# Member marks read from PSUM, one norm for six tiles, and an earlier place for constants, casts and queries in a fused attention and expert kernel

## What was changed

- `chosen` becomes bf16 and goes straight to the rank matmuls, once for each of the two choices; the addition into `member` is gone. The numbers of the experts that `chosen` is compared with are copied to PSUM once (`iota_ps`). A matmul on zeros (`none`) opens the accumulation of the ranks.
- The second norm's root and Newton step are done for tiles 0 to 5 together, after the last head, interleaved with the logits of the last two tiles; the third chain before is then the second and last.
- GpSimd makes its constants right after its first DMA issues, and its first products wait for VectorE's products of head 0.
- The loads of ctx tiles 0 and 1 go to ScalarE's queue; the raw weights are loaded one step earlier, and casts and `split_lo` follow them (`split_lo` 1 after head 5, 2 after head 7, and so on, 6 after head 15). The cast of expert 7 no longer follows a root.
- VectorE makes the first queries ahead of the products of head 0. TensorE runs four more filler matmuls ahead of head 0.

```diff
-            for g in (0, 1):
-                load_tiles(X, x, s_x, g)
-                load_tiles(C, ctx, s_ctx, g)
+            load_tiles(X, x, s_x, 0)
+            load_tiles(X, x, s_x, 1)
+            load_tiles(C, ctx, s_ctx, 1)
             sp.wait_ge(s_kpd, 16)
             load_toep(0)
             load_toep(1)
-            load_tiles(C, ctx, s_ctx, 2)
+            load_raw(sp, slice(0, 1), RAW[0])
             load_toep(2)
             load_toep(3)
-            load_raw(sp, slice(0, 1), RAW[0])
+            load_tiles(C, ctx, s_ctx, 2)
+            load_raw(sp, slice(1, 2), RAW[1])
             load_tiles(C, ctx, s_ctx, 3)
-            for e in range(1, RAWS):
-                load_raw(sp, slice(e, e + 1), RAW[e])
-            load_after = {8: 3, 10: 4, 12: 5, 14: 6}
+            load_raw(sp, slice(2, 3), RAW[2])
+            load_after = {6: 3, 8: 4, 10: 5, 12: 6, 14: 7}
...
+            nc.gpsimd.memset(none[:], 0.0).then_inc(s_const, 1)
+            # the iotas, affine_select and two tensor_scalars, before in the loop at h == 4
...
-            split_after = {5: 0, 7: 1, 9: 2, 11: 3, 13: 4, 15: 5}
+            split_after = {4: 0, 5: 1, 7: 2, 9: 3, 11: 4, 13: 5, 15: 6}
             pool.wait_ge(s_kT, 1)
+            pool.wait_ge(s_kv0, 1)
...
+            act.dma_start(flt[:], ssm).then_inc(s_flt, 16)
             act.dma_start(skip_sb[:], skip.rearrange("(h a) -> h a", a=1)).then_inc(s_flt, 16)
-            act.dma_start(flt[:], ssm).then_inc(s_flt, 16)
+            for n in range(2):
+                act.dma_start(C[:, n, :], tile_rows(ctx, n)).then_inc(s_ctx[0], 16)
...
-            roots = [PAIR[0], slice(2, B), slice(0, 4), PAIR[2], PAIR[3]]
+            roots = [PAIR[0], slice(2, B), slice(0, 6), PAIR[3]]
...
-            split_hi(5)
-            wrap(14)
+            split_hi(6)
+            wrap(14, 15)
+            split_hi(7)
             take_root(2)
-            wrap(15)
-            split_hi(6)
-            normalise(0, slice(0, 4))
-            split_hi(7)
+            normalise(0, slice(0, 6))
             take_root(3)
-            normalise(1, PAIR[2])
-            take_root(4)
-            normalise(2, PAIR[3])
+            normalise(1, PAIR[3])
...
+            query(PAIR[0])
             dve.wait_ge(s_kT, 1)
             step(products(nc.vector, 0, 0))
             wrap_products(nc.vector.tensor_copy, 0).then_inc(s_kv0, 1)
-            query(PAIR[0])
             dve.wait_ge(s_route, 1)
+            dve.wait_ge(s_const, 15)
+            step(nc.vector.tensor_copy(iota_ps, iota_e[:, 0, :]))
...
-                step(tt(chosen[:, :, PAIR[g], :], iota_e[:, PAIR[g], :].unsqueeze(1).to_broadcast([P, K, 2, E]),
-                        top_e[:, PAIR[g], 0:K].rearrange("p b k -> p k b").unsqueeze(3).to_broadcast([P, K, 2, E]),
-                        ALU.is_equal))
-                tt(member[:, PAIR[g], :], chosen[:, 0, PAIR[g]], chosen[:, 1, PAIR[g]], ALU.add).then_inc(s_member, 1)
+                mark_members(g)
+            def mark_members(g):
+                tt(chosen[:, :, PAIR[g], :], iota_ps.unsqueeze(1).unsqueeze(1).to_broadcast([P, K, 2, E]),
+                   top_e[:, PAIR[g], 0:K].rearrange("p b k -> p k b").unsqueeze(3).to_broadcast([P, K, 2, E]),
+                   ALU.is_equal).then_inc(s_member, 1)
...
-            n = aggregate(PAIR[2], 1)
-            summed(H - 1)
-            settle(n)
-            variance(PAIR[2], 1)
-            for n in reciprocal_root(PAIR[2], 1, 3):
-                settle(n)
-            shifts(PAIR[2])
+            settle(aggregate(slice(0, 6), 1))
+            variance(slice(0, 6), 1)
+            ln_chain = reciprocal_root(slice(0, 6), 1, 2)
...
             transpose_c(1)
+            keep_clock(Z1[:, 1, :], CLOCK_C)
             convolve(0, 1)
...
+            nc.tensor.matmul(rank_ps.rearrange("p b e -> p (b e)"), ones[:], none[:], start=True, stop=False)
+            ranks(slice(0, 6))
```

More of the change, by code:

```diff
@@ L65, in xattn_moe_kernel @@
     SNAP = 1.5 * 2 ** 30
-    CLOCK0, CLOCK1, CLOCK2 = 6, 6, 4
+    CLOCK0, CLOCK_C, CLOCK1, CLOCK2 = 6, 4, 6, 4
     assert HD == P and G == 8 and LT == 2 and FT == 2 and B == 8 and E == 8 and NBLK == 23
@@ L139, in xattn_moe_kernel @@
         top_e = sb("top_e", [P, B, E], U32)
-        chosen = sb("chosen", [P, K, B, E])
+        chosen = sb("chosen", [P, K, B, E], BF16)
         logits = sb("logits", [P, B, E])
         q_logits = sb("q_logits", [P, B, E])
-        member = sb("member", [P, B + 1, E], BF16)
+        none = sb("none", [P, (B + 1) * E], BF16)
         gap = sb("gap", [P, B])
@@ L196, in xattn_moe_kernel @@
         q_route_ps = [T[:, :, 2 * CW:2 * CW + E] for T in X1_bank]
+        iota_ps = TA[:, 0, 2 * CW + 2 * E:2 * CW + 3 * E]
         rank_ps = TA[:, 0, 0:(B + 1) * E].rearrange("p (b e) -> p b e", e=E)
@@ L359, in _ @@
                     load_raw(sp, slice(e, e + 1), RAW[e])
-            sp.wait_ge(s_lo, E - RAWS)
-            load_raw(sp, slice(E - 1, E), RAW[E - 1])
             for g in range(NG):
@@ L390, in _, with iota @@
                     pool.dma_start(X[:, n, :], tile_rows(x, n)).then_inc(s_x[g], 16)
+            nc.gpsimd.memset(none[:], 0.0).then_inc(s_const, 1)
+            def iota(dst, pattern, base=0, rows=0):
+                nc.gpsimd.iota(dst, pattern, base=base, channel_multiplier=rows,
+                               allow_small_or_imprecise_dtypes=True).then_inc(s_const, 1)
+            iota(iota_e[:], [[0, B], [1, E]])
+            iota(iota_b[:], [[1, NBLK]])
+            iota(tri[:], [[1, E], [-1, E]])
+            iota(full[:], [[0, E], [P, T // P]])
+            iota(iota_rb[:], [[-1, P]])
+            iota(iota_bp[:], [[P, NBLK]])
+            iota(part[:], [[0, 1]], rows=1)
+            iota(tile_at[:], [[0, K], [P, B], [0, NBLK]])
+            iota(spare[:], [[P, NBLK]], base=K * T, rows=1)
+            pool.wait_ge(s_const, 12)
+            nc.gpsimd.affine_select(out=before[:], in_=ones[:], compare_op=ALU.is_gt, fill=0.0, base=0,
+                                    pattern=[[1, P]], channel_multiplier=-1).then_inc(s_const, 1)
+            nc.gpsimd.tensor_scalar(tri[:], tri[:], 0.0, None, ALU.is_gt).then_inc(s_const, 1)
+            nc.gpsimd.tensor_scalar(iota_bp[:], iota_bp[:], SNAP, None, ALU.add).then_inc(s_const, 1)
             w_hi_f = w_hi[:].bitcast(F32)
@@ L458, in _ @@
         def _(act):
+            act.dma_start(flt[:], ssm).then_inc(s_flt, 16)
             act.dma_start(skip_sb[:], skip.rearrange("(h a) -> h a", a=1)).then_inc(s_flt, 16)
-            act.dma_start(flt[:], ssm).then_inc(s_flt, 16)
-            act.dma_start(wr_sb[:], w_route.rearrange("(t p) e -> p t e", p=P)).then_inc(s_wr, 16)
-            act.wait_ge(s_warm, 1)
-            nc.scalar.activation(warm[:, 1:2], warm[:, 0:1], ACT.Sqrt)
+            for n in range(2):
+                act.dma_start(C[:, n, :], tile_rows(ctx, n)).then_inc(s_ctx[0], 16)
             act.wait_ge(s_flt, 2 * 16)
@@ L469, in _ @@
             act.dma_start(kpad_d, kpad).then_inc(s_kpd, 16)
-            roots = [PAIR[0], slice(2, B), slice(0, 4), PAIR[2], PAIR[3]]
+            act.dma_start(wr_sb[:], w_route.rearrange("(t p) e -> p t e", p=P)).then_inc(s_wr, 16)
+            act.wait_ge(s_warm, 1)
+            nc.scalar.activation(warm[:, 1:2], warm[:, 0:1], ACT.Sqrt)
+            roots = [PAIR[0], slice(2, B), slice(0, 6), PAIR[3]]
             def take_root(n):
@@ L514, in _ @@
             evacuate_q(0)
-            wrap(1)
             evacuate_k(1)
+            wrap(1, 2)
             take_root(1)
-            wrap(2, 3)
+            wrap(3)
+            split_hi(0)
+            wrap(4)
             query(PAIR[1])
-            wrap(4)
+            split_hi(1)
+            wrap(5)
             query(PAIR[2])
-            wrap(5)
             evacuate_q(1)
-            split_hi(0)
-            split_hi(1)
+            split_hi(2)
             wrap(6)
@@ L530, in _ @@
             evacuate_q(2)
-            split_hi(2)
+            split_hi(3)
             wrap(8, 9)
-            split_hi(3)
+            split_hi(4)
             wrap(10)
@@ L537, in _ @@
             evacuate_q(3)
-            split_hi(4)
+            split_hi(5)
             wrap(12, 13)
-            split_hi(5)
-            wrap(14)
+            split_hi(6)
+            wrap(14, 15)
+            split_hi(7)
             take_root(2)
-            wrap(15)
-            split_hi(6)
-            normalise(0, slice(0, 4))
-            split_hi(7)
+            normalise(0, slice(0, 6))
             take_root(3)
-            normalise(1, PAIR[2])
-            take_root(4)
-            normalise(2, PAIR[3])
+            normalise(1, PAIR[3])
             nc.scalar.activation(warm[:, 2:3], warm[:, 0:1], ACT.Exp)
@@ L746, in beside @@
                 if h in (6, 10, 14):
-                    if h == 6:
-                        dve.wait_ge(s_const, 15)
                     settle(group_logits(h // HG - 1))
@@ L751, in beside @@
```

(45 more changed lines are left out.)

## The program it belongs to

```python
def xattn(k, v, q, ssm_kernel, D, head_dim):          # k = v = ctx, q = layernorm(x)
    kv = einsum('bhil,bhjl->bijhl', k_, v_)           # 16 heads of 8 rows, L = 256
    y = irfft(rfft(kv, 512) * rfft(ssm_kernel, 512))[..., :L]   # causal convolution
    out = y + kv * D[None, None, None, :, None]
    return einsum('bijhl,bhil->bjhl', out, q_)        # reshaped to (8, 128, 256)

def ffn(x, Wr, Wg, Wu, Wd):                           # 8 experts, 2 of them per row
    probs = softmax(x @ Wr)
    topk_w, topk_idx = top_k(probs, 2)
    topk_w = topk_w / sum(topk_w)
    for i in range(8):
        w_i = sum(topk_w * (topk_idx == i))
        output += w_i * ((silu(x @ Wg[i]) * (x @ Wu[i])) @ Wd[i])

x = x + xattn(ctx, ctx, layernorm(x), ssm_kernel, D, 8)
x = x + ffn(layernorm(x), Wr, Wg, Wu, Wd)
```

## The kernel as it stood

| | us |
|---|---|
| time, median of 3 runs | 176.81 |
| the profiled execution, its own time | 177.63 |
| its span | 175.6 |
| PE busy | 129.1 |
| DVE busy | 113.0 |
| POOL busy | 98.7 |
| ACT busy | 71.1 |

### Profiler output for the unedited kernel

How to read it: one execution, slowest core, us unless ns; L and a number is a source line. 1 busy time by engine, 2 the same in 40 slices (tenths; PEclk the granted TensorE clock), 3 DMA queues, 4 the chain that set the end, 5 groups by cost and what they waited for, 6 DMA issues and landing times.

```text
span 175.6 us, 2651 instructions
## 1 busy us (share of the span) xinstructions
PE 129.1 (74%) x648; PEld 91.9 (52%) x649; DVE 113.0 (64%) x291; ACT 71.1 (41%) x166; POOL 98.7 (56%) x97
## 2 busy tenths in 40 slices
PE   4609999979793999504049899999999999991000
PEld 1406556536443466204034588888888888870000
DVE  1396588999999956998998353544444454430363
ACT  4206186574852030071290245555464555551000
POOL 8196316999999807016005755777777774444000
PEclk9999999999998559975555999999999999999555
DMA  3879922654538300030110241323332343112785
GB/s 104 270 170 336 294 50 42 175 152 157 175 92 278 114 0 0 4 119 0 62 60 32 90 118 43 112 96 113 93 119 90 92 117 90 36 53 90 239 302 176
DMA packets 17752, 20.86 MB, mean 119 GB/s; under 512 B 2288, under 2 KB 16144, under 8 KB 17744
## 3 DMA queue, kind: packets, MB, share of 16 engines
q1 hardware_dynamic: 14400, 13.64, 25.4%
q0 software_dynamic: 2400, 6.56, 11.9%
q10 hardware_dynamic: 944, 0.57, 1.1%
HBM read 15.62 MB, written 5.14 MB: 118 GB/s over the span
## 4 chain that ended last, share of the span: by engine, by line
PE 56%; DVE 25%; DMA 6%; issue 6%; SPq 2%; ACT 1%; POOL 1%; POOLq 0%; DVEq 0%
PE x_banks L1057 6%; PE x_banks L1058 6%; PE x_banks L1059 6%; DVE oT L615 5%; PE Z L943 5%; PE Z L944 5%; PE Z L945 4%; DVE terms L612 4%; PE Z L1057 3%; DMA oT<-choice_rows 3%; DVE X L612 3%; PE Z L1059 3%; PE Z L1058 3%; PE Z L1092 3%; PE x_banks L1071 3%
## 5 line engine op out<-in xcount | busy, mean ns | idle before, releaser
L396 POOL TENSOR_TENSOR w_lo<-w_raw,w_hi 128x1536 fp32r<-128x1536 f32 x8 | 27.6, 3448 | 19.6 <-ACT w_hi L498 19.6
L435 POOL DMA_INDIRECT terms<-xn_rows,src_tok x23 | 22.9, 995 | 18.6 <-DVE src_tok L615 11.9
L453 POOL DMA_INDIRECT choice_rows<-terms,dst_row x23 | 22.7, 986 | 14.5 <-ACT terms L584 9.6
L612 DVE TENSOR_TENSOR terms<-Z,qx 128x640 f32<-128x640 f32 (+1 forms) x32 | 20.5, 686 | 8.0 <-PE Z L945 8.0
L300 POOL TENSOR_TENSOR kv<-kx 128x640 f32<-128x640 f32 x15 | 19.1, 1292 | 8.1 <-PE Z L945 4.3
L612 DVE TENSOR_TENSOR C<-x_banks,C 128x256 f32<-128x256 f32 x23 | 9.8, 424 | 19.1 <-ACT C L570 19.1
L1057 PE MATMUL x_banks<-w_hi,xh 128*128 x46 | 20.0, 434 | 0.2 <-DVE xl L612 0.2
L615 DVE TENSOR_REDUCE oT<-terms 128x128 f32<-128x1024 f32 x16 | 19.3, 1207 | 0.0
L612 DVE TENSOR_TENSOR xl<-x_banks,xh 128x256 fp32r<-128x256 f32 x23 | 9.8, 424 | 13.2 <-ACT xh L564 13.2
L1059 PE MATMUL x_banks<-w_hi,xl 128*128 x46 | 18.2, 396 | 0.0
L1058 PE MATMUL x_banks<-w_lo,xh 128*128 x46 | 18.2, 395 | 0.0
(11 more groups left out here) (143 smaller groups left out, 260.9 us busy)
## 6 DMA issues: line engine op xcount, KB each, us to landing
toep<-kpad SPq DMA_DIRECT2D x16, 128.0 KB, 3.5
w_raw<-in_L_ffn_Wg SPq DMA_DIRECT2D x8, 256.0 KB, 4.1
w_raw<-in_L_ffn_Wu SPq DMA_DIRECT2D x8, 256.0 KB, 4.4
w_raw<-in_L_ffn_Wd SPq DMA_DIRECT2D x8, 256.0 KB, 4.9
C<-in_ctx SPq DMA_DIRECT2D x8, 128.0 KB, 3.4
xn_rows<-Q SPq DMA_DIRECT2D x4, 256.0 KB, 2.1
C<-choice_rows SPq DMA_DIRECT2D x4, 256.0 KB, 4.0
oT<-choice_rows SPq DMA_DIRECT2D x4, 256.0 KB, 5.1
```

Source lines behind the costliest of these rows:

```text
L396: nc.gpsimd.tensor_tensor(w_lo[:, e, :], w_raw[:, s, :], w_hi_f[:, e, :], ALU.subtract).then_inc(s_lo, 1)
L435: pool.indirect_dma_start(rows[:, k % 4, :], None, xn_d, bass.IndirectOffsetOnAxis(ap=src_tok[:, k:k + 1], axis=0)).then_inc(s_gath[k % 4] ...
L453: pool.indirect_dma_start(y_d, bass.IndirectOffsetOnAxis(ap=dst_row[:, n:n + 1], axis=0), ys[:, n % 4, :], None).then_inc(s_scat[n % 4], 16)
L612: return nc.vector.tensor_tensor(dst, a, b, op)
```

## Timing with the edit

The kernel now needs 5.6% less time.

The changed kernel takes 167.15 us (median of 4 runs, 166.17 to 167.63), the kernel before 176.72 us (median of 4, 176.6 to 177.88). The ratio is 0.944, with a 95% interval of 0.937 to 0.950: about 9.6 us faster. The profiled execution took 167.62 us, and its span is 165.6 us against 175.6 us. Some executions of one and the same kernel take a few per cent longer than the rest (the kernel before took 175.87 to 183.25 us in seven runs on one chip), and the ratios leave these out.

The account below looks back on a forecast made before the run. VectorE, TensorE and GpSimd were taken to set the end of the first 90 us in turns, with VectorE held up by GpSimd the largest term. 7.1 + 2 + 3 - 1.3 - 1 = 9.8 us gained, so 167.0 us, range 161.5 to 172.

Parts of the forecast that it names:

- VectorE held up by GpSimd: First 90 us: tiny VectorE operations last as long as a GpSimd operation beside them; the largest term, 7.1 us.
- the start: Before the first convolution: queries leave the path and products run without GpSimd beside them; 2 us gained after Toeplitz rows.
- the variance: Second norm's end: the last GpSimd subtraction is over before the variance comes, so its 2.85 us wait goes; 2.7 us gained.
- the stretch of the stall: Heads around `member`: 1.1 us from `chosen`, 3.3 us from dropping `member`, perhaps 3 us from TensorE's clock.
- a loss of 1 us: GpSimd before the last product: one subtraction more (3.44 us) takes back about 1 us.
- Marks of groups of heads run in 0.2 us beside a busy GpSimd: Comparisons choosing experts: with one operand in PSUM, `chosen` takes 0.2 us beside a busy GpSimd; 1.1 us, plus 3.3 for `member`.
- The slow clock behind the stall of `member` gives back 3 us: TensorE after the `member` stall: up to 2 us a head lost to slow clock; perhaps 3 us come back.
- The rows of the Toeplitz matrix: At the start: these rows may then come last, taking about 0.9 us off the 2.9 us gain.
- Six normalisations ahead of the last root cost 1.3 us: ScalarE in the second norm: six normalisations stand ahead of the last root, a loss of about 1.3 us.

## Looking back

### Why the prediction was right on the time, and which steps of it missed

The forecast was 167.0 us (161.5 to 172), and 167.15 us was measured. The mechanism, VectorE held up by GpSimd, was right. That the total came so near was luck: in the traces the start came out 3.9 us worse than forecast and the variance 0.85 us; against that stand 2.1 us of the first group's marks and 1.4 us between the third and the fourth attention add, for which the forecast had no term, 0.8 us more than forecast in the stretch of the stall, and a loss of 1 us that did not come. Of the 1.4 us, 0.79 us is a chain of four small operations of the norm that no longer stands between the heads.

The main cause is shown: small VectorE operations no longer wait for GpSimd's running operation. The kernel before with only the marks of the chosen experts changed (expert numbers in PSUM, no addition into `member`) took 172.13 us, 4.9 us less. With the six-tile norm and the last casts in front of the roots added, it took 165.62 us, no slower than the whole change. Putting only the operand of the marks back into SBUF in the changed kernel cost 2.7 us (169.84 us), with a wait of 3.11 us in place of a 0.19 us instruction.

- **Marks of groups of heads run in 0.2 us beside a busy GpSimd: right.** They took 0.19 us. The step counted only 1.1 and 3.3 us for one of the groups (the second) and left out the first, where `chosen` and `member` took 1.35 and 1.16 us before. The stretch of that group, from the first to the second attention add, became 2.1 us shorter.
- **The slow clock behind the stall of `member` gives back 3 us: right, and somewhat small.** Filler matmuls in the kernel before that only kept the clock up brought the third attention add to 63.35 us in place of 66.94, 3.6 us earlier. In the changed kernel stall and clock together gave 8.2 us in the stretch from the second to the third add (20.0 to 11.8 us), where the forecast has 7.4. One row was misread: 1.67 + 1.47 + 1.47 us are the three parts of one head, not two heads, and at full clock the three take 2.2 us, so 2.4 us a head was lost.
- **The variance is freed of 2.7 us: the wait is gone, the term was mis-sized.** It is 0.17 us now. But while it stood, TensorE did the last attention add (2.18 us, at a granted clock of 0.50), and the logits need that add in either kernel; it takes 1.97 us now, at 0.56. From the last head's sum to the logits it is 2.05 us now, 3.9 us before: 1.85 us came back.
- **The start brings 2 us: this step failed.** The first attention add came 1.9 us later (34.71 against 32.81 us). It missed twice. First, the early work of VectorE did shrink as foreseen (4.82 to 1.83 us), but the first convolution starts only 1.0 us earlier, at 14.11 in place of 15.11 us. In the chain of waits the four added filler matmuls stand right ahead of it with 1.71 us, and the forecast has no term for them. The rows of the Toeplitz matrix, which it priced at 0.9 us, were requested from 9.1 us on, and such a load took 3.3 to 5.0 us to land, so the first landed between 12.4 and 14.1 us by this estimate, beside the fillers; what the fillers cost by themselves stays open. Second, and larger: the first subtraction, moved one head earlier, meets the Newton product of the first norm, which then takes 3.29 us and its successor 1.18 us. TensorE idles 2.2 us and falls to a granted clock of 0.50. The same mechanism that the prediction priced at two places was not looked for at the place to which the change moves a subtraction. Moving that subtraction back behind the next head's product (and the second subtraction likewise) gave 163.79 us, 3.4 us less, and the add at 31.81 us. Even that is only 0.3 to 1.8 us earlier than in the five profiles with the old start (32.10 to 33.56 us), so the 2 us are not shown there either.
- **Six normalisations ahead of the last root cost 1.3 us: right in size.** From the logits to the index matmuls it takes 8.34 us in place of 7.08, so 1.26 us more. Of this 0.96 us is the idle time of VectorE's reciprocal, for ScalarE's root behind the 3.06 us of normalisations. Most of the rest is the norm's chain, which now stands between the logits and the new rows: their addition starts 1.68 us behind the logits in place of 1.41.
- **One more subtraction ahead of the last product costs 1 us: it cost nothing.** GpSimd was done with its last products at 55.1 us, 2.1 us earlier than before, since its first two subtractions now start at 18.2 and 25.9 us in place of 28.1 and 33.9. With the first put off to 21.1 us the last products were done at 53.8 us, and the kernel was faster.

The six-tile norm entered the prediction only as a loss. Together with the casts in front of the roots it is worth about 6.5 us once the marks are short (172.13 to 165.62 us, measured on two chips; 0.972 and 0.935 of the kernel before). Not all of that is waiting: the chain of 0.79 us between the heads is in it. With the marks alone, the four-tile norm between the heads met GpSimd's subtractions (3.92 and 1.12 us) and the next variance the last one (2.85 us). With the casts added but not the norm moved, one variance waited 10.7 us.

### What to carry to other kernels

A VectorE instruction of far more than its usual length, with a GpSimd instruction ending at the same moment, is a wait that no idle column shows. Put one operand in PSUM, drop the instruction, or move it to where GpSimd is idle. After any change that shifts either engine, look again at every small all-SBUF instruction on the chain of waits, the moved ones first: here one repair moved the collision to the norm, and another part of the change made a new one worth 3.4 us.

### What the runs showed of the hardware

- Which instructions of VectorE waited beside a GpSimd product or subtraction: products with both inputs in SBUF (3.29 us for 128x6 elements), and `tensor_scalar` from SBUF to SBUF (2.85 us for 128x2, 3.92 and 10.70 us for 128x4). Not held were those with an input in PSUM (the mark of 0.19 us, the X addition of 0.68 us), `tensor_reduce` (1.21 us), the statistics (0.74 us) and, once, a reciprocal on 128x4 (0.17 us, with the subtraction of 62.48 us running beside it). The Trainium skill, page "SBUF — State Buffer", section "Who interferes with whom", states that a VectorE instruction with two SBUF inputs contends with a GpSimd instruction that reads SBUF, and that `tensor_scalar` can enter a mode that contends when its operands allow it. The traces agree.
- A wait can outlast the operation that it began behind: 3.92 us across the end of a product and a whole subtraction, and 10.70 us across the end of a product and three subtractions (10.20 us). So the waiting instruction is not sure to be the next one, and GpSimd work without a gap can make the wait as long as its row. The same section of the Trainium skill states that whichever issues first has the shared pair for its whole instruction, and that the other is blocked. At the start of both waits the traces agree; both went on past the end of the operation that had issued first. That the time of the kernel with the 10.70 us wait fell at 170.87 or at 176.2 to 177.0 us fits an instruction that sometimes gets in between. Only the long case has a profile here, and the kernel before spread from 175.67 to 183.23 us on the same chip too, so that stays an inference.
- In the changed kernel a gap of 2.2 us on TensorE at 22 to 24.5 us was followed by a granted clock of 0.50 from 26 to 28 us (the 1.2 GHz level), and in the kernel before one of 3.1 us at 52.5 us by about 10 us of it (0.50 to 0.53 from 56 to 66 us). In the run with the marks' operand put back into SBUF, a gap of 1.49 us at 39.7 us was followed by none (1.00 from 38 to 65 us). With twelve filler matmuls in the gap of 3.1 us, 0.45 us of it was left idle and the clock stayed at 1.00.
